# Audio tower on one core: patch embedding and attention in one sequence of turns, four embedding pieces at the end of each

### Which function is being tuned?

```python
tokens = jnp.einsum('bnpd,edp->bne', patches, Wr) + b          # embedding, 128 wide
h = tokens
h = h + attn(layernorm(h))                                     # 8 heads of 16, 46 tokens
h = h + ffn(layernorm(h))
# ffn: softmax router over E = 64 experts, top 42, softmax of those gives the gates,
# every expert: gelu(x @ w1[e] + b1[e]) @ w2[e] + b2[e]  (128 -> 256 -> 128), gated sum
```

### What was edited?

Attention no longer begins after embedding. One sequence of 23 turns holds both: turn t embeds half of group t // 2 (the first 16 turns), normalises a group first in every even turn from 2 on, projects quad t - 3, scores quad t - 4, and transposes, weighs and projects out quad t - 5. Each turn has five positions for the attention, normalisation and routing steps, and a function names the turn and position of each step of the second normalisation and of the router. The four embedding pieces of the turn stand behind all five positions, in the programs of TensorE, ScalarE and VectorE alike. Buffers move so that both stages fit: the score banks are shared with the transposed probabilities, two projection banks with the weighed values, embedding's frame transposes alternate between two banks, `k_blk`, `pT` and `o_st` are single instead of double, and weights of slot 1 are split only after the last embedding turn. The loops over groups are unrolled. The first normalisation is done in place in `xn`.

The core of the diff:

```diff
-        TURNS = 2 * GROUPS + 7
+        EMBED_TURNS = 2 * GROUPS
+        TURNS = EMBED_TURNS + 7
...
+        def embedded(t):
+
+            return (t // 2, t % 2 * 4) if t < EMBED_TURNS else None
+
+        def first_norm(t):
+
+            return t // 2 - 1 if t % 2 == 0 and 0 <= t // 2 - 1 < GROUPS else None
+
+        def second_norm(g, what):
...
+            at, pos = {"centre": (8, 4), "square": (9, 0), "variance": (9, 0), "eps": (9, 0), "invert": (9, 0),
+                       "spread": (9, 2), "scaled": (9, 2), "x_hi": (9, 3), "x_lo": (9, 4), "logits": (9, 3),
+                       "q0": (9, 3), "exp": (9, 4), "q1": (10, 0), "q2": (10, 2), "gates": (10, 3), "q3": (11, 1), "cw": (11, 4)}[what]
+            return 2 * g + at, pos
+
+        def due(t, pos, what):
+
+            return [g for g in range(GROUPS) if second_norm(g, what) == (t, pos)]
...
-                if not (first and k < 4):
-                    pe.wait_ge(s_xt_lo, g * XT_STEPS + k - 3)
+                if g == 0:
+                    if k >= 4:
+                        pe.wait_ge(s_xt_lo, k - 3)
+                else:
+                    pe.wait_ge(s_xt_lo, g * XT_STEPS + k - 1)
...
-            tokens(0, 0, first=True)
-            tokens(1, 1)
-            tokens(2, 0)
-            with pe.Fori(1, GROUPS // 2 - 1) as j:
-                tokens(2 * j + 1, 1)
-                tokens(2 * j + 2, 0)
-            tokens(GROUPS - 1, 1, last=True)
+            def unit(t, k):
+
+                if embedded(t) is None:
+                    return
+                g, k0 = embedded(t)
+                if g + 1 < GROUPS:
+                    transpose_frames(g + 1, k0 + k)
+                for f in range(2 * (k0 + k), 2 * (k0 + k) + 2):
+                    embed(g, f)
...
             for t in range(TURNS):
...
+                for pos in range(5):
+                    if pos == 0:
...
+                        if quad(t, 4) is not None:
+                            scores(t - 4)
+                        if quad(t, 3) is not None:
+                            project_in(t - 3)
+                        if first_norm(t) is not None:
+                            first_centre(first_norm(t))
+                    if pos == 1 and first_norm(t) is not None:
+                        variance(first_norm(t), ln)
+                    if pos == 3 and first_norm(t) is not None:
+                        spread(first_norm(t), ln)
+                    for g in due(t, pos, "variance"):
+                        variance(g, l2)
+                    for g in due(t, pos, "spread"):
+                        spread(g, l2)
+                    for g in due(t, pos, "logits"):
+                        logits(g)
+                    for g in due(t, pos, "centre"):
+                        second_centre(g)
+                    if pos == 2 and quad(t, 5) is not None:
+                        flip(t - 5)
+                    if pos == 3 and quad(t, 5) is not None:
+                        weigh(t - 5)
+                    if pos == 4 and quad(t, 5) is not None:
+                        project_out(t - 5)
+                for k in range(4):
+                    unit(t, k)
...
```

ScalarE and VectorE end each of their first 14 turns in the same way:

```diff
+                if embedded(t) is not None and embedded(t)[0] + 1 < GROUPS:
+                    for k in range(4):
+                        frames_hi(embedded(t)[0] + 1, embedded(t)[1] + k)
...
+                if embedded(t) is not None and embedded(t)[0] + 1 < GROUPS:
+                    for k in range(4):
+                        frames_lo(embedded(t)[0] + 1, embedded(t)[1] + k)
```

More of the change, by code:

```diff
@@ L202, in audio_tower, with quad @@
         s_out = sem("s_out")
-        TURNS = 2 * GROUPS + 7
[L206 to L216, removed]
+        EMBED_TURNS = 2 * GROUPS
+        TURNS = EMBED_TURNS + 7
+        def quad(t, lag):
+            return t - lag if 0 <= t - lag < QUADS else None
@@ new lines, in embedded @@
+        def embedded(t):
[3 more added lines that the diff above has]
+        def second_norm(g, what):
+            late = {"centre": (18, 0), "square": (18, 1), "variance": (18, 2), "eps": (18, 2), "invert": (18, 2),
+                    "spread": (18, 4), "scaled": (18, 4), "x_hi": (18, 4), "x_lo": (18, 4), "logits": (19, 0),
+                    "q0": (19, 2), "exp": (19, 2), "q1": (19, 3), "q2": (19, 4), "gates": (19, 4), "q3": (20, 1), "cw": (20, 1)}
+            if g == GROUPS - 3:
+                return late[what]
+            late = {"centre": (19, 2), "square": (19, 3), "variance": (19, 3), "eps": (19, 4), "invert": (19, 4),
+                    "spread": (20, 0), "scaled": (20, 0), "x_hi": (20, 1), "x_lo": (20, 1), "logits": (20, 1),
+                    "q0": (20, 2), "exp": (20, 3), "q1": (20, 4), "q2": (21, 1), "gates": (21, 1), "q3": (21, 2), "cw": (21, 2)}
+            if g == GROUPS - 2:
+                return late[what]
+            late = {"centre": (21, 0), "square": (21, 0), "variance": (21, 1), "eps": (21, 1), "invert": (21, 1),
+                    "spread": (21, 3), "scaled": (21, 3), "x_hi": (21, 3), "x_lo": (21, 3), "logits": (21, 4),
+                    "q0": (21, 4), "exp": (21, 4), "q1": (22, 0), "q2": (22, 1), "gates": (22, 1), "q3": (22, 2), "cw": (22, 2)}
+            if g == GROUPS - 1:
+                return late[what]
+            at, pos = {"centre": (8, 4), "square": (9, 0), "variance": (9, 0), "eps": (9, 0), "invert": (9, 0),
+                       "spread": (9, 2), "scaled": (9, 2), "x_hi": (9, 3), "x_lo": (9, 4), "logits": (9, 3),
+                       "q0": (9, 3), "exp": (9, 4), "q1": (10, 0), "q2": (10, 2), "gates": (10, 3), "q3": (11, 1), "cw": (11, 4)}[what]
+            return 2 * g + at, pos
@@ L346, in split @@
                                    ALU.subtract).then_inc(w_split, 1)
[L348 to L352, removed]
+            split(0, 0, 0)
             pool.tensor_tensor(quarter_mask[:, :], head_mask[:, 0:4], head_mask[:, 4:8], ALU.add).then_inc(s_const, 1)
@@ L395, in _ @@
             for t in range(TURNS):
[L396 to L408, removed]
+                for pos in range(5):
+                    for g in due(t, pos, "invert"):
+                        invert(g, 2, l2)
+                    if pos == 0 and quad(t, 3) is not None:
+                        mask(t - 3)
+                    if pos == 1 and first_norm(t) is not None:
+                        invert(first_norm(t), 0, ln)
+                    if pos == 2 and quad(t, 4) is not None:
+                        weights_of(t - 4)
+                    for g in due(t, pos, "x_lo"):
+                        low_part(g)
+                    for g in due(t, pos, "cw"):
+                        gate_weights(g)
+                if t == EMBED_TURNS:
+                    pool.wait_ge(s_tok, GROUPS)
+                    split(1, 1, 0)
             with pool.Fori(0, EX2) as i:
@@ L424, in _, with transpose_frames @@
                     mm.then_inc(s_wt, 1)
-            def transpose_frames(g, k, first):
+            def transpose_frames(g, k):
                 p, half = k // 2, k % 2
@@ L436, in transpose_frames, with embed @@
                                       ident[0:PM, 0:PM])
                 mm.then_inc(s_xt, 1)
-            def embed(g, f, slot):
+            def embed(g, f):
                 r, s = f % STRIDE, f // STRIDE
[L442 to L447, removed]
+                hi = xT_hi[:, g % 2, r, :, 2 * s:2 * s + PN]
+                lo = xT_lo[:, g % 2, r, :, 2 * s:2 * s + PN]
+                w_h = weight_taps(x_hi, w_hi, f // 4)[:, f % 4, :]
+                w_l = weight_taps(x_lo, w_lo, f // 4)[:, f % 4, :]
+                if f == 0:
+                    pe.wait_ge(s_xt_lo, (g + 1) * XT_STEPS)
+                    if g:
+                        pe.wait_ge(s_tok_out, g)
+                o = ps[:, TOKEN_BANK, 0:GN]
+                pe.matmul(o, w_h, lo, start=(f == 0), stop=False)
+                pe.matmul(o, w_l, hi, start=False, stop=False)
+                mm = pe.matmul(o, w_h, hi, start=False, stop=(f == PATCH - 1))
@@ L448, in embed, with centre @@
                 if f == PATCH - 1:
                     mm.then_inc(s_tok, 1)
[L451 to L460, removed]
+            def centre(g, l):
+                pe.matmul(ps[:, LN_BANK, 0:GN], centring[:, :], hT[:, g * GN:(g + 1) * GN],
+                          start=True, stop=True).then_inc(l["xc"], 1)
@@ L461, in variance @@
+            def variance(n, l):
+                pe.wait_ge(l["sq"], n + 1)
                 for a in range(GP):
-                    mm = pe.matmul(ps[0:PN, bank, GN + 2 * a:GN + 2 * a + 1], squares[:, a * PN:(a + 1) * PN], ones_mean[:, 0:1],
+                    mm = pe.matmul(ps[0:PN, LN_BANK, GN + 2 * a:GN + 2 * a + 1], sq[:, a * PN:(a + 1) * PN], ones_mean[:, 0:1],
                                    start=True, stop=True)
[L464 to L485, removed]
+                mm.then_inc(l["var"], 1)
@@ L487, in _, with spread @@
+            def spread(n, l):
```

(232 more changed lines are left out.)

162 lines of the change are left out of this document (70 added, 92 removed).

### What does the profiler show before the change?

How to read it: one execution, slowest core, us unless ns; L and a number is a source line. 1 busy time by engine, 2 the same in 40 slices (tenths; PEclk the granted TensorE clock), 3 DMA queues, 4 the chain that set the end, 5 groups by cost and what they waited for, 6 DMA issues and landing times.

```text
span 1335.0 us, 21897 instructions
## 1 busy us (share of the span) xinstructions
PE 1274.1 (95%) x6828; PEld 1050.2 (79%) x6828; DVE 1100.1 (82%) x1349; ACT 949.4 (71%) x1437; POOL 331.6 (25%) x297
## 2 busy tenths in 40 slices
PE   5998788769999999999999999999999999999998
PEld 5997566547888888888888888888888888888886
DVE  3332477657999999999999999999999999999997
ACT  3443355537878888787878788878787887888786
POOL 3111455421222222222222222222222222222220
PEclk7999899859999999999999999999999999999999
DMA  5440000032333333333233333332333233333321
GB/s 170 121 117 22 1 1 2 1 86 93 117 120 124 113 106 106 106 106 106 106 106 117 118 124 118 106 106 106 106 106 106 106 112 121 123 118 109 106 99 46
DMA packets 44848, 129.67 MB, mean 97 GB/s; under 512 B 4818, under 2 KB 32786, under 8 KB 36754
## 3 DMA queue, kind: packets, MB, share of 16 engines
q1 hardware_dynamic: 44818, 129.26, 29.2%
HBM read 126.98 MB, written 2.26 MB: 97 GB/s over the span
## 4 chain that ended last, share of the span: by engine, by line
PE 89%; DVE 4%; ACT 2%; POOL 1%; issue 1%; SPq 1%; DMA 0%; ACTq 0%; DVEq 0%; POOLq 0%
PE ps L644 13%; PE ps L634 13%; PE ps L646 13%; PE ps L635 13%; PE ps L633 13%; PE ps L645 13%; PE ps L445 2%; PE ps L435 2%; PE ps L446 1%; PE ps L447 1%; PE ps L469 1%; PE ps L512 1%; PE ps L462 1%; PE ps L528 1%; ACT cbuf L758 1%
## 5 line engine op out<-in xcount | busy, mean ns | idle before, releaser
L826 ACT ACTIVATE gbuf<-ps,b_col 128x512 f32<-128x512 f32 (+1 forms) x768 | 511.3, 666 | 200.6 <-PE ps L635 200.4
L1047 DVE TENSOR_TENSOR gbuf<-gbuf,cbuf 128x1024 f32<-128x1024 f32 (+1 forms) x384 | 511.6, 1332 | 73.1 <-ACT gbuf L826 62.5
L1054 DVE TENSOR_TENSOR parts_lo<-gbuf,parts_hi 128x1024 fp32r<-128x1024 f32 (+1 forms) x384 | 475.3, 1238 | 6.2 <-ACT parts_hi L835 6.2
L835 ACT ACTIVATE parts_hi<-gbuf 128x1024 fp32r<-128x1024 f32 (+1 forms) x384 | 390.1, 1016 | 4.0 <-DVE gbuf L1047 4.0
L644 PE MATMUL ps<-parts_lo,w_hi 128*128 128x512 f32 (+1 forms) x768 | 299.5, 390 | 0.7 <-DVE parts_lo L1054 0.7
L634 PE MATMUL ps<-x_hi,w_lo 128*128 128x512 f32 (+1 forms) x768 | 295.0, 384 | 0.0
L635 PE MATMUL ps<-x_hi,w_hi 128*128 128x512 f32 (+1 forms) x768 | 294.5, 383 | 0.0
L633 PE MATMUL ps<-x_lo,w_hi 128*128 128x512 f32 (+1 forms) x768 | 293.7, 382 | 0.2
L646 PE MATMUL ps<-parts_hi,w_hi 128*128 128x512 f32 (+1 forms) x768 | 293.6, 382 | 0.0
L645 PE MATMUL ps<-parts_hi,w_lo 128*128 128x512 f32 (+1 forms) x768 | 292.8, 381 | 0.0
L342 POOL TENSOR_TENSOR pool_tick<-eps_cols 128x1 f32<-128x1 f32 x62 | 11.9, 193 | 767.5 <-PE ps L646 767.5
(11 more groups left out here) (124 smaller groups left out, 842.2 us busy)
## 6 DMA issues: line engine op xcount, KB each, us to landing
cbuf<-comb_scratch SPq DMA_DIRECT2D x62, 1472.0 KB, 6.3
w_raw<-in_L_ffn_w SPq DMA_DIRECT2D x128, 128.0 KB, 5.9
gbuf<-in_x SPq DMA_DIRECT2D x32, 256.0 KB
gbuf<-in_x SPq DMA_DIRECT2D x32, 112.0 KB
cbuf<-comb_scratch SPq DMA_DIRECT2D x4, 512.0 KB, 4.6
out_y<-cbuf SPq DMA_DIRECT2D x5, 256.0 KB, 2.8
W_raw<-in_L_tok_W SPq DMA_DIRECT2D x1, 1024.0 KB, 4.9
cbuf<-comb_scratch SPq DMA_DIRECT2D x2, 448.0 KB, 4.2
```

The lines of the kernel that those rows point to most:

```text
L826: act.activation(gbuf[:, gs, s:s + m], ps[:, 6 + t % 2, 0:m], ACT.Gelu, bias=b1_col[:, b, :]).then_inc(gelu_done, 1)
L835: act.activation(g_hi[:, gs, s:s + n], gbuf[:, gs, s:s + n], ACT.Copy).then_inc(hi_done, 1)
L1047: dve.tensor_tensor(gbuf[:, gs, s:s + n], gbuf[:, gs, s:s + n], cbuf[:, cs, s:s + n], ALU.mult).then_inc(mul_done, 1)
L1054: dve.tensor_tensor(g_lo[:, gs, s:s + n], gbuf[:, gs, s:s + n], g_hi[:, gs, s:s + n].bitcast(F32), ALU.subtract).then_inc(lo_done, 1)
```

### What were the times without the change?

| | |
|---|---|
| time, median of 3 runs | 1339.23 us (1337.95 to 1341.86) |
| time of the profiled execution | 1336.86 us |
| its span | 1335.0 us |
| TensorE products busy | 1274.1 us, 95% |
| VectorE busy | 1100.1 us, 82% |
| ScalarE busy | 949.4 us, 71% |
| GpSimd busy | 331.6 us, 25% |
| mean granted TensorE clock | 0.973 of full speed |

### What was predicted before the run?

TensorE was taken to set the pace of the first 300 us, the rest unchanged. Opening turns 20, merged turns 213 and last seven 58 us made 291 against 273 us: 18 us more, 1357 us, 8 in 10 between 1328 and 1382 us.

### What happened to the run time?

New time over old: 1.0477, so slower.

The changed kernel takes 1402.76 us (1401.19 to 1404.46, 4 runs) against 1338.59 us for the kernel before, measured beside it; the ratio is 1.0477, 95% interval 1.0462 to 1.0491. It is slower by 64 us.

A forecast was written before the change was run, and what follows sets the result against it.

The forecast's parts named there:

- the wait that the forecast named: In a merged turn's attention half, the first normalisation's chain through GpSimd's power and diagonal; part of 2.5 us idle a turn.
- the price of the drain: Last seven turns, with three quads' projections and late normalisations: 8.25 us each, 58 us, against some 35 us before.
- the sum: Stretch ahead of the FFN: 238 us plus some 35 us before, 20 + 213 + 58 us after; 291 against 273 us.
- The change removes no work: First 300 us: TensorE's work stays, a merged turn holding 6.7 + 7.2 = 13.9 us of it.
- The merged turn: Embedding and attention in one turn: 13.9 us of TensorE work plus 2.5 us idle, 16.4 us; thirteen take 213 us.
- The 7.2 us taken from attention before: TensorE's busy time per attention turn in the kernel before: 57.5 of 66 us over eight quads.
- Turns 0 to 2: Three opening turns of embedding in the changed kernel, put at 20 us.
- 8 x 13.3 = 106.4 us: Embedding in the kernel before: eight groups at 13.3 us each, first normalisation included.
- The sixteen attention turns of the kernel before: Attention before the change: 16 turns at 8.25 us, of which 1.05 us a turn idle on TensorE.
- The strongest way to the other side: Merged turns idle under 1 us on TensorE, last seven turns 45 us: 14 us less, 1325 us; no separate chance given.

### Why was the prediction wrong?

The direction was right (slower), and so was the wait that the forecast named; the size was wrong. 18 us were forecast and 64 us came, 1357 us against 1402.8 us, outside the range that ended at 1382 us. The step that failed most is the price of the drain, the last seven turns; beside it the sum had no term for TensorE's clock.

The main cause of the outcome: a turn's four embedding pieces, put behind all of its attention and normalisation steps, leave TensorE with nothing to fill its waits in that half of the turn. With the pieces spread one by one between the positions, and nothing else altered, the kernel takes 1334.5 us and not 1402.8 us. The thirteen merged turns shrink from 218.7 to 156.7 us, half by idle time (36.1 to 4.3 us) and half by speed (products busy 182.7 to 152.4 us, clock 0.84 to 0.98). The second part is the drain: from the start of turn 16 to the first product of the experts' second bias it takes 100.6 us where 55.8 us were needed before. Spreading the pieces leaves it at 99.0 us, so it belongs to the merging, and in that kernel it takes back 43 of the 48 us won ahead of turn 16 (201.7 against 250 us). Most of it is work that the merging moved there: 487 products run in it and not 246, and of its 45 us more TensorE is busy for 32 us (71.2 against 39.0 us) and waits for 13 us. Those 241 products stood ahead of turn 16 before, and that part should have become shorter for it; because of the unfilled waits and the clock behind them it became 19 us longer.

Point by point:

- "The change removes no work": holds, 6828 products before and after.
- The merged turn, forecast at 13.9 us of TensorE work and 2.5 us idle, 16.4 us in all: it took 16.8 us, of which 2.8 us idle. The named wait was the right one: GpSimd's power and diagonal kept the spread waiting 18.6 us in these turns. With the pieces moved as one block between the variance and the spread (the product that waits for that diagonal) the wait is gone and the kernel takes 1362.3 us, 40.5 us less. The forecast of TensorE's work was nearly met (182.7 / 13 = 14.0 us), but by luck: the same products take 11.7 us with the pieces spread, where the clock stays up at 0.98. The 7.2 us taken from attention before came from stretches with a clock of 0.95 and 0.91, and the sum left out that embedding, at 1.00 before, would now run in part at the low clock.
- That low clock costs by itself: with 100 products without use set into TensorE's waits of the first 16 turns, the kernel took 1386.0 us, 16.8 us less. In the changed kernel the granted clock falls from 1.00 to half within a wait of 1.69 us; the embedding products behind it start 0.31 us apart, later 0.17 us. The Trainium skill, TensorE: Matmul & The Clock Gate, section HAM oscillation, describes a kernel whose every tile begins at half clock because the wait for a transfer before it, of about 3 to 5 us, drops the clock. The trace agrees in kind, though with shorter waits: none in the merged turns is over 2.2 us.
- Turns 0 to 2, priced at 20 us: they ended at 50.5 us, start-up included, which the forecast left out of both sums. In the kernel before the start-up lies in embedding, which was priced at 8 x 13.3 = 106.4 us and was over at 126 us. The first is 30.5 us more than priced, the second 19.6 us, so 11 us are missed in the difference. With the pieces spread turns 0 to 2 end at 45.0 us, so 5.5 us of the eleven are again the normalisation with nothing in its waits, in turn 2, and the clock (0.80 against 0.85); the other 5.5 us were mis-sized.
- The sixteen attention turns of the kernel before, priced at 16 x 8.25 = 132 us: they took 124 us. The price was read from the stretch 167 to 233 us, eight turns; the other eight took 58 us together. Eight us are missed in the difference.
- The step that failed most is the drain: "some 35 us" before and 58 us after, 23 us more. From the start of turn 16 to the bias product it was 55.8 us before and 100.6 us after, 45 us more. The forecast priced seven turns at 8.25 us each, which is the price of a turn in the steady middle. In the drain 487 products run where 246 did: the scores of four quads where before it was one, five weighings and output projections against three, three quads' input projections against none, the last first normalisation, and four second ones against two and the spread of a third, with no embedding beside them. The clock is 0.63 (0.69 before) and TensorE idles 29 us (17 us before). With 42 products without use in the drain's last four turns the kernel took 1397.9 us, 4.9 us less.
- The strongest way to the other side, that TensorE would idle under 1 us in a merged turn: that happens only with the pieces spread (4.3 us in thirteen turns), and even then a drain of 99 us leaves under 4 us of gain (1334.5 against 1338.0 us measured beside it).

The four misses, 22 us in the drain, 11 us at the start, 8 us in the attention turns of the kernel before and 5.5 us in the merged turns, make up the 46 us between forecast and result.

What stays open: how much of the drain's 32 us of busy time is the number of products and how much their clock, and how the moved quads and normalisations share in it. A shorter lag, so that fewer turns are left behind the last embedding, was not tried.

### What carries over to other kernels?

When two stages are merged so that one fills the waits of the other, the filler has to stand in program order at the wait, above all at the longest one: the same merging was 3.5 us faster or 64 us slower than the kernel before by nothing but the place of four pieces. Look at the granted clock beside the waits: 32 us of unfilled waits here came with 30 us of slower products, so here they cost twice their length. And price the drain of a deeper pipeline from the drain of the old one plus the work that moves into it at the drain's own clock, not from a turn of the steady middle.

### What did the runs show of the hardware?

Products without use made the kernel faster: with 100 of them in TensorE's waits the granted clock of the merged turns was 0.95 and not 0.84, TensorE's own products took 158.9 us and not 182.7 us, and the time fell by 16.8 us. Nor did the waits have to be filled whole here to keep the clock up: with four embedding taps of three products each set singly between the steps of a turn it was 0.98, although TensorE still idled 19 of 176.9 us.
